# Layer norms with paired statistics buffers, and the feed-forward's first loads recorded ahead of its layer norm

### What does this kernel compute?

```python
x = x + attn_a(_layernorm(x), ...)   # 16 heads, rotary embedding, softmax, causal mask applied after it
x = x + ffn(_layernorm(x), ...)      # shared expert + 16 routed experts (top 4 of 16, 2 of 4 groups)
x = x + attn_b(_layernorm(x), ...)   # 16 heads, sliding window of 256, causal
x = x + ffn(_layernorm(x), ...)      # the same weights again

def _layernorm(x, axis=-1, eps=1e-5):
    m = jnp.mean(x, axis=axis, keepdims=True)
    v = jnp.var(x, axis=axis, keepdims=True)
    return (x - m) / jnp.sqrt(v + eps)
```

### What was edited?

In `emit_ln`, ScalarE casts each chunk straight into its place in `xn`, so that `lnbf` and its two slots go away; the squares and the sums read it there, and the normalised values are later written over it. The block's `m1`, `m2` and `m3` exist twice and alternate from block to block, and so do the PSUM banks (0 and 1, then 2 and 3). `m4` stays single. In the attention, `rp1` and `rp2` move to the other end of SBUF. The allocations of the feed-forward and its first loads (the constants, both `sgsu` buffers, `sd` 0 and `dw` 0) are recorded before the layer norm's instructions and not behind them; `eg0` moves to the upper end of SBUF and its load now waits for the layer norm, as that of `eg1` did.

```diff
     def emit_ln():
-        lnbf = ar_top("lnbf", (128, 2 * QCA), BF16)
         lnsq = ar_top("lnsq", (128, 2 * QCA), BF16)
-        m1 = ar_top("m1", (128, QCA), F32)
-        m2 = ar_top("m2", (128, QCA), F32)
-        m3 = ar_top("m3", (128, QCA), F32)
+        m1p = ar_top("m1", (128, 2 * QCA), F32)
+        m2p = ar_top("m2", (128, 2 * QCA), F32)
+        m3p = ar_top("m3", (128, 2 * QCA), F32)
         m4 = ar_top("m4", (128, QCA), F32)
         xin_tok = k.tok("dxin")
-        prev_last = None
+        prev_last = {0: None, 1: None}
         sq_war = {0: None, 1: None}
         mm_war = {0: None, 1: None}
         for qc in range(NQA):
             q0 = qc * QCA
+            par = qc % 2
+            m1 = m1p[:, par * QCA:(par + 1) * QCA]
+            m2 = m2p[:, par * QCA:(par + 1) * QCA]
+            m3 = m3p[:, par * QCA:(par + 1) * QCA]
+            pb0, pb1 = 2 * par, 2 * par + 1
             for ccx in range(CC):
                 slot = ccx % 2
                 war = mm_war.get(slot)
-                tb = k.op("s", lambda e, ccx=ccx, slot=slot, q0=q0:
-                          e.copy(lnbf[:, slot * QCA:(slot + 1) * QCA],
-                                 sb["x"][:, ccx * S + q0:ccx * S + q0 + QCA]),
-                          waits=[xin_tok, war, sq_war[slot]], inc="act")
-                tq = k.op("v", lambda e, slot=slot:
+                xnc = sb["xn"][:, ccx * S + q0:ccx * S + q0 + QCA]
+                tb = k.op("s", lambda e, ccx=ccx, q0=q0, xnc=xnc:
+                          e.copy(xnc, sb["x"][:, ccx * S + q0:ccx * S + q0 + QCA]),
+                          waits=[xin_tok], inc="act")
+                tq = k.op("v", lambda e, slot=slot, xnc=xnc:
                           e.tensor_mul(lnsq[:, slot * QCA:(slot + 1) * QCA],
-                                       lnbf[:, slot * QCA:(slot + 1) * QCA],
-                                       lnbf[:, slot * QCA:(slot + 1) * QCA]),
+                                       xnc, xnc),
                           waits=[tb, war], inc="vec")
                 sq_war[slot] = tq
-                k.mmw(0, lambda e, slot=slot, ccx=ccx:
-                      e.matmul(P[0][:], sb["ones_bf"][:],
-                               lnbf[:, slot * QCA:(slot + 1) * QCA],
+                k.mmw(pb0, lambda e, xnc=xnc, ccx=ccx, pb0=pb0:
+                      e.matmul(P[pb0][:], sb["ones_bf"][:], xnc,
                                start=(ccx == 0), stop=(ccx == CC - 1)),
                       waits=[tb], start=(ccx == 0), stop=(ccx == CC - 1))
-                mm_war[slot] = k.mmw(1, lambda e, slot=slot, ccx=ccx:
-                      e.matmul(P[1][:], sb["ones_bf"][:],
+                mm_war[slot] = k.mmw(pb1, lambda e, slot=slot, ccx=ccx, pb1=pb1:
+                      e.matmul(P[pb1][:], sb["ones_bf"][:],
                                lnsq[:, slot * QCA:(slot + 1) * QCA],
                                start=(ccx == 0), stop=(ccx == CC - 1)),
                       waits=[tq], start=(ccx == 0), stop=(ccx == CC - 1),
                       noinc="force")
-            t1 = k.prd("s", 0, lambda e: e.mul(m1[:], P[0][:], 1.0 / H), waits=[prev_last])
-            t2 = k.prd("s", 1, lambda e: e.mul(m2[:], P[1][:], 1.0 / H), waits=[prev_last])
-            t3 = k.op("v", lambda e: e.tensor_mul(m3[:], m1[:], m1[:]),
-                      waits=[t1, prev_last], inc="vec")
-            t4 = k.op("v", lambda e: e.tensor_sub(m2[:], m2[:], m3[:]), waits=[t2, t3], inc="vec")
-            t5 = k.op("s", lambda e: e.activation(m3[:], m2[:], AF.Ln, bias=sb["eps_sb"][:, 0:1]),
-                      waits=[t4], inc="act")
-            t6 = k.op("s", lambda e: e.activation(m2[:], m3[:], AF.Exp, scale=-0.5),
-                      waits=[t5], inc="act")
-            t7 = k.op("v", lambda e: e.tensor_mul(m3[:], m1[:], m2[:]), waits=[t6], inc="vec")
-            lastc = prev_last
+            pl = prev_last.get(par)
+            t1 = k.prd("s", pb0, lambda e, m1=m1, pb0=pb0: e.mul(m1, P[pb0][:], 1.0 / H),
+                       waits=[pl])
+            t2 = k.prd("s", pb1, lambda e, m2=m2, pb1=pb1: e.mul(m2, P[pb1][:], 1.0 / H),
+                       waits=[pl])
+            t3 = k.op("v", lambda e, m3=m3, m1=m1: e.tensor_mul(m3, m1, m1),
+                      waits=[t1, pl], inc="vec")
+            t4 = k.op("v", lambda e, m2=m2, m3=m3: e.tensor_sub(m2, m2, m3),
+                      waits=[t2, t3], inc="vec")
+            t5 = k.op("s", lambda e, m3=m3, m2=m2: e.activation(
+                m3, m2, AF.Ln, bias=sb["eps_sb"][:, 0:1]), waits=[t4], inc="act")
+            t6 = k.op("s", lambda e, m2=m2, m3=m3: e.activation(
+                m2, m3, AF.Exp, scale=-0.5), waits=[t5], inc="act")
+            t7 = k.op("v", lambda e, m3=m3, m1=m1, m2=m2: e.tensor_mul(m3, m1, m2),
+                      waits=[t6], inc="vec")
+            lastc = pl
+            m4_guard = k.tok("vec")
             for ccx in range(CC):
-                t8 = k.op("v", lambda e, ccx=ccx, q0=q0:
-                          e.tensor_mul(m4[:], sb["x"][:, ccx * S + q0:ccx * S + q0 + QCA], m2[:]),
-                          waits=[t6, lastc], inc="vec")
-                lastc = k.op("v", lambda e, ccx=ccx, q0=q0:
+                t8 = k.op("v", lambda e, ccx=ccx, q0=q0, m2=m2:
+                          e.tensor_mul(m4[:], sb["x"][:, ccx * S + q0:ccx * S + q0 + QCA], m2),
+                          waits=[t6, lastc, m4_guard], inc="vec")
+                lastc = k.op("v", lambda e, ccx=ccx, q0=q0, m3=m3:
                              e.tensor_sub(sb["xn"][:, ccx * S + q0:ccx * S + q0 + QCA],
-                                          m4[:], m3[:]),
+                                          m4[:], m3),
                              waits=[t7, t8], inc="vec")
+            prev_last[par] = lastc
             last = lastc
-            prev_last = last
         return last
...
+    def ffn_alloc_preload():
+        pre = {}
...
         k.dma("y", esel_sb[:], ap["esel"], "dcst")
         tcs = k.dma("y", cbias_sb[:], ap["cbias"], "dcst")
         trw = k.dma("g", rw_sb[:], ap["rwT"], "gcst")
         cast_done = k.tok("fcst")
+        pre["tl_sgsu"] = [k.dma("y", sgsu_sl[i][:], sc["sgsu"][i], f"fs{i}",
+                                waits=[cast_done]) for i in range(2)]
+        pre["tl_sd0"] = k.dma("y", sd_sl[0][:], sc["sd"][0], "fd0",
+                              waits=[cast_done])
+        pre["tl_dw0"] = k.dma("y", dw_sl[0][:], sc["dwcc"][0], "fw0",
+                              waits=[cast_done])
...
-                tl = k.dma("y", sgsu_sl[sl][:], sc["sgsu"][hc], f"fs{sl}",
-                           waits=[cast_done, sl_free[sl]])
+                if qc == 0 and hc < 2:
+                    tl = pre["tl_sgsu"][hc]
+                else:
+                    tl = k.dma("y", sgsu_sl[sl][:], sc["sgsu"][hc], f"fs{sl}",
+                               waits=[cast_done, sl_free[sl]])
...
                 tl = k.dma("y", eg_sl[sl][:], sc["expgu"][ee], f"fe{sl}",
-                           waits=[cast_done, ed_free[sl], ln_guard if sl == 1 else None])
+                           waits=[cast_done, ed_free[sl], ln_guard])
...
+            elif nxt is not None and nxt.startswith("ffn"):
+                pre = ffn_alloc_preload()
             emit_ln()
...
             elif nxt is not None and nxt.startswith("ffn"):
-                emit_ffn()
+                emit_ffn(pre)
```

More of the change, by code:

```diff
@@ L289, in ar_top @@
         off = (T[0] - nbytes) // align * align
-        assert off >= A[0], f"SBUF top-arena overflow at {name}"
+        assert off >= A[0], (
+            f"SBUF top-arena overflow at {name}: off={off} A={A[0]} short={A[0]-off}")
         T[0] = off
@@ L415, in attn_alloc_preload @@
         pre["wsl"] = [ar(f"w{i}", (128, 1024), BF16) for i in range(2 * nqk + 1)]
-        pre["rp1"] = ar("rp1", (128, QCA), F32)
-        pre["rp2"] = ar("rp2", (128, QCA), F32)
         pre["qsq"] = ar("qsq", (128, 2 * QCA), BF16)
@@ L468, in emit_attn @@
         pre["wo_sl"] = wo_sl
+        pre["rp1"] = ar_top("rp1", (128, QCA), F32)
+        pre["rp2"] = ar_top("rp2", (128, QCA), F32)
         selAB = pre["selAB"]
@@ L898, in emit_attn @@
         return tadd
-    def emit_ffn():
-        FLV = int(os.environ.get("FFN_LV", "5"))
+    def ffn_alloc_preload():
+        pre = {}
         esel_sb = ar("esel", (NE, NE * 128), BF16)
@@ L929, in emit_ffn @@
         dw_sl = [ar(f"dw{i}", (128, 4096), BF16) for i in range(2)]
[L930 to L933, removed]
+        eg_sl = []
         k.dma("y", esel_sb[:], ap["esel"], "dcst")
@@ L938, in emit_ffn @@
         cast_done = k.tok("fcst")
+        pre["tl_sgsu"] = [k.dma("y", sgsu_sl[i][:], sc["sgsu"][i], f"fs{i}",
[4 more added lines that the diff above has]
+                              waits=[cast_done])
+        for nm_ in ("esel_sb", "cbias_sb", "rw_sb", "comb_fm", "hh", "sco_fm",
+                    "scT", "sbT", "msk", "cnt", "ctm", "gs", "gct", "gtm", "gm",
```

(27 more changed lines are left out.)

### Where does the old version spend its time?

The page is one execution under the profiler, slowest core; times in us unless marked ns, Lnnn a source line. Parts: engine busy times, 40 slices in busy tenths (PEclk is TensorE's granted clock), DMA queues, the critical chain, the costliest instruction groups (busy, mean ns, idle before and its releaser), DMA issues.

```text
span 5895.5 us, 49192 instructions; the slowest of 8 cores (5846.7 to 5895.5 us)
## 1 busy us (share of the span) xinstructions
PE 4029.0 (68%) x17358; PEld 1573.2 (27%) x17616; DVE 1827.9 (31%) x2863; ACT 1228.2 (21%) x1494; POOL 10.0 (0%) x23
## 2 busy tenths in 40 slices
PE   0000477777777656898989875676664689898988
PEld 0000222222222122343434331222221234343433
DVE  0001534443333353212121225555555321212120
ACT  0000144444444511101010112333322100101010
POOL 0000000000000000000000000000000000000000
PEclk9999788888888877898999896888877899898977
DMA  9998000000000002343323320000000233332323
GB/s 131 127 111 114 3 16 10 10 1 10 10 2 1 4 20 72 115 137 121 135 106 134 111 108 6 6 11 9 5 8 16 86 118 136 114 137 109 138 91 150
DMA packets 73067, 404.67 MB, mean 69 GB/s; under 512 B 8416, under 2 KB 9056, under 8 KB 44416
## 3 DMA queue, kind: packets, MB, share of 16 engines
q1 hardware_dynamic: 70480, 342.72, 16.7%
q0 software_dynamic: 2352, 58.79, 8.8%
HBM read 451.87 MB, written 67.11 MB: 88 GB/s over the span
## 4 chain that ended last, share of the span: by engine, by line
PE 58%; DVE 17%; another core or an unknown queue 9%; issue 6%; ACT 6%; DMA 2%; DVEq 0%; POOL 0%; ACTq 0%; SPq 0%; POOLq 0%
PE PPa L1097 9%; PE PPb L1104 8%; PE P L1145 8%; ACT ebuf L730 4%; PE P L1134 4%; PE P L525 3%; PE PPa L1061 3%; PE PPb L1068 3%; PE P L780 3%; DVE nacc L581 2%; DVE dinv L831 2%; PE P L630 2%; DMA sgsu<-sgsu_bf 2%; PE P L536 2%
## 5 line engine op out<-in xcount | busy, mean ns | idle before, releaser
L1097 PE MATMUL PPa<-xn,eg 128*128 128x512 bf16 x2040 | 573.7, 432 | 0.5 <-issue 0.4
L1104 PE MATMUL PPb<-xn,eg 128*128 128x512 bf16 x1972 | 534.5, 412 | 7.2 <-issue 3.4
L730 ACT ACTIVATE ebuf<-PPa,bias_sb 128x1024 bf16<-128x1024 f32 x344 | 382.4, 1112 | 632.1 <-PE PPa L715 631.8
L367 PE MATMUL PPa<-lnbf,ones_bf 128*128 128x512 bf16 x125 | 63.7, 510 | 636.8 <-ACT lnbf L357 621.6
L1111 DVE TENSOR_TENSOR t2b<-silu_t,PPb 128x512 bf16<-128x512 bf16 x256 | 176.0, 688 | 928.2 <-PE PPb L1104 924.6
L1145 PE MATMUL P<-hh,dw 128*128 128x512 bf16 x2004 | 461.3, 386 | 2.5
L730 ACT ACTIVATE ebuf<-PPb,bias_sb 128x1024 bf16<-128x1024 f32 x344 | 381.9, 1110 | 101.0 <-PE PPb L715 92.4
L1109 ACT ACTIVATE silu_t<-PPa 128x512 bf16<-128x512 f32 x256 | 152.9, 597 | 1149.1 <-PE PPa L1097 1123.9
L525 PE MATMUL P<-xn,w 128*128 128x512 bf16 x972 | 269.4, 421 | 107.6 <-DVE nacc L581 33.9
L780 PE MATMUL P<-ebuf,zv 128*66 128x512 bf16 x480 | 206.0, 429 | 145.3 <-DVE aout L853 73.4
L1104 PEld LDWEIGHTS PPb<-xn,eg 128*128 128x128 bf16 x2048 | 220.1, 107 | 307.2 <-issue 135.6
(11 more groups left out here) (152 smaller groups left out, 4039.8 us busy)
## 6 DMA issues: line engine op xcount, KB each, us to landing
eg<-expgu_bf SPq DMA_DIRECT2D x128, 1024.0 KB, 5.0
sgsu<-sgsu_bf SPq DMA_DIRECT2D x128, 512.0 KB, 3.4
dw<-dwcc_bf SPq DMA_DIRECT2D x64, 1024.0 KB, 6.8
sd<-sd_bf SPq DMA_DIRECT2D x64, 512.0 KB, 4.4
expgu_bf<-expgu POOLq DMA_DIRECT2D x4, 4096.0 KB, 420.8
x<-xin SPq DMA_DIRECT2D x8, 1024.0 KB, 132.1
sgsu_bf<-sgsu POOLq DMA_DIRECT2D x1, 8192.0 KB, 289.7
dwcc_bf<-dwcc POOLq DMA_DIRECT2D x1, 8192.0 KB, 550.4
```

The costliest lines, as they stand in the source:

```text
L730: e.activation(dst, src, AF.Exp, bias=bias_ap[:, 0:1], scale=0.125),
L1097: e.matmul(P[pp][:], eg_sl[sl][:, (h2 * 8 + ccx) * 128:(h2 * 8 + ccx) * 128 + 128], sb["xn"][:, ccx * S + q0:ccx * S + q0 + QCA], start=(c ...
L1104: e.matmul(P[2 + pp][:], eg_sl[sl][:, 2048 + (h2 * 8 + ccx) * 128:2048 + (h2 * 8 + ccx) * 128 + 128], sb["xn"][:, ccx * S + q0:ccx * S + q ...
```

### How fast was the old version?

| | |
|---|---|
| timed executions | 5905.96 and 6304.61 us (median 6105.28) |
| profiled execution, its own time | 5897.01 us |
| its span (slowest core, core 6) | 5895.5 us |
| spans of the 8 cores | 5846.7 to 5895.5 us |
| granted TensorE clock, mean of core 6 | 0.874 of full speed |
| busy: TensorE / VectorE / ScalarE | 4029.0 / 1827.9 / 1228.2 us |
| first 560 us | weights are cast to bfloat16 in HBM; the other engines wait at a barrier |
| `xn` written by the layer norms (VectorE, 128 operations) | 88.6 us in all |
| squares of the layer norms (VectorE, 128 operations) | 53.3 us in all |
| first matmul group of the shared expert, idle before it for `sgsu` loads | 26.6 us |

### Did it help?

The kernel needs nearly the same time, 0.43% less.

The ratio to the kernel before is 0.9957, with a 95% interval of 0.9944 to 0.997. So the change saves 0.43%, about 25 us, between 18 and 33 us. The medians over all executions were 5984.9 us after (31 executions, 5840.46 to 6335.22) and 6028.81 us before (29, 5861.28 to 6354.21). In many executions of either kernel the cores of one die, sometimes of both, had a lower granted clock and took longer, so the ratio leaves these out, and all that follows compares cores 0 to 3, which ran at 0.88 in both profiles (the one after is of an execution of 5984.9 us, with 0.853 to 0.856 on cores 4 to 7).

The account below looks back on a forecast made before the run. VectorE was taken to set the layer norm's order, with TensorE's low clock the next limit once casts run ahead; about 15 us (11 to 21) saved from about 5900 us gave 5886 us, range 5855 to 5915 us.

Parts of the forecast that it names:

- the pairing can't overlap two blocks: Layer norm: paired buffers and banks can't move a block's statistics under the normalisation of the block before, given VectorE's program order.
- the early loads bring nothing: Feed-forward's first loads: no gain, since SyncE has no layer norm work and issued `sgsu` at 2117.28 us already.
- attention and feed-forward unchanged: Attention and feed-forward, nearly all of the time, were to stay as they are.
- The prediction's way to a slower kernel: Layer norm: ScalarE's casts slow 256 VectorE operations of 0.69 us by a tenth, costing 18 us; ends at about 5900 us.
- the size of the term: Layer norms: 0.8 us saved per later block, up to 1.5 us; with first blocks 11 to 21 us, about 15 us.
- 4 first ones at half of that: First block of each of four layer norms: saves half of a later block's 0.8 us (up to 1.5 us).
- the next limit: Layer norm blocks with all eight casts done ahead: TensorE at its low clock, matmuls following one another after 0.43 us.
- fourteen matmuls at 0.43 us, 6.0 us: Block's squares to sums: fourteen low-clock matmuls give 6.0 us; first square and last drain add about 0.8, making 6.8 us.
- the level: Whole kernel before the change: executions of about 5900 us, the base for the predicted 5886 us.
- within 2%: Whole kernel: time within 2% of before, chance 0.95; faster by over 2% 0.03, slower by over 2% 0.02.

### Why was the prediction wrong, and what was right in it?

**The cause.** The change saves 25 us because ScalarE's casts no longer wait for one of two slots to come free. Each of the four layer norms fell from 98.5-100.6 us to 93.1-94.1 us, 23.4 us in all (means of cores 0 to 3, as all sums in this part). The time that VectorE waited ahead of its squares shows where, here in the second layer norm of core 0 (groups by line: busy time, mean ns | idle before, and what ended it), first the kernel before, then the kernel after, then the kernel after with filler matmuls in TensorE's idle stretches:

```profile
L361 DVE TENSOR_TENSOR lnsq<-lnbf 128x512 bf16<-128x512 bf16 x32 | 13.3, 424 | 16.3 <-ACT lnbf L357 8.9 <-PE PPa L372 7.0
```

```profile
L366 DVE TENSOR_TENSOR lnsq<-xn 128x512 bf16<-128x512 bf16 x32 | 13.3, 424 | 9.5 <-PE PPb L375 5.2 <-PE PPa L375 2.8 <-ACT xn L363 0.9
```

```profile
L375 DVE TENSOR_TENSOR lnsq<-xn 128x512 bf16<-128x512 bf16 x32 | 13.3, 424 | 6.4 <-PE PPb L386 3.9 <-ACT xn L372 0.9 <-PE PPa L386 0.8
```

The wait for ScalarE's casts fell from 8.9 to 0.9 us. With the tiles and banks single again, and only the casts freed, the layer norms took 95.1, 93.4, 93.8 and 93.5 us, 21.8 of the 23.4 us; with the pairing alone they took 98.8 to 100.4 us, and the ratio was 1.0009 (0.9986 to 1.0031). So the pairing by itself brings nothing, and is at most 1.6 us of the gain.

**Right: the pairing can't overlap two blocks.** The prediction said that VectorE's squares stand behind the last normalising operation in program order, so that a second set of tiles and banks moves nothing. With the pairing alone the four layer norms took 398.4 us, against 397.6 us before.

**Right: the early loads bring nothing.** SyncE has no work in the layer norm, and issued `sgsu` at 2117.71 us right behind the barrier before the change, at 2115.19 us after it. With the loads kept and the old layer norm put back, the stretch from the first cast to the end took 5293.5 us, against 5291.5 us before. The first feed-forward was 4.7 us shorter in the kernel after, but took 1281.3 us with the loads alone, against 1282.0 us before. Of the 4.7 us, 2.3 us lie ahead of its first shared matmul and come with the new layer norm and not with the loads: the granted clock there was 0.588 instead of 0.559. In the second feed-forward the same stretch is 1.4 us longer, at 0.588 instead of 0.618. The prediction had attention and feed-forward unchanged, and the rest of the 4.7 us is within the scatter between cores (1279.5 to 1284.3 us before).

**Right: casts beside the normalisation cost VectorE nothing.** Its normalising operations stayed at 0.69 us with up to eight casts under them. The prediction's way to a slower kernel, operations a tenth longer and 18 us lost, didn't come about.

**Wrong: the size of the term.** A layer norm has one first block, right behind a barrier, and three later ones, each behind the normalisation of another. The prediction had 0.8 us saved in each of the 12 later blocks, up to 1.5 us where the clock rises midway, and half of that in each of the 4 first ones: 11.2 to 21 us, "about 15". Measured on cores 0 to 3, from the first square to the reading of the sums:

| | before | after | saved | forecast |
|---|---|---|---|---|
| 12 later blocks, each | 7.50 us | 6.25 us | 1.25 us | 0.8 us (up to 1.5) |
| 4 first blocks, each | 7.11 us | 4.81 us | 2.30 us | 0.4 us (up to 0.75) |
| all 16 | | | 24.2 us | 11.2 to 21 us, about 15 |

The seven operations between the sums and the normalisation gave back 0.13 us a block, the normalisation gained 0.08 us; with that it comes to 23.4.

The step of the sum that failed is "4 first ones at half of that"; the prediction gave no reason for the half. A first block gains most. In the second, third and fourth layer norm every matmul of the first block takes 0.38 us after the change: TensorE's clock is at the high one of its two levels (2.4 GHz), as it was before the change in most of these blocks, so that the ring of slots (cast, square, matmul and three hand-overs, 1.88 us for two chunks) was what held them. These three saved 2.45 us each. The first layer norm's, behind 560 us without a matmul, begins at the low level (1.2 GHz; matmuls of 0.63 us) and saved 1.86 us. In a later block the clock starts at the low level too, matmuls follow one another after 0.43 us, and TensorE soon is the next limit, as the prediction said. The same ring cost 7.1 and 7.5 us before the change, with the clock high and low; what was behind it differed, 4.8 and 6.25 us.

The second miss: fourteen matmuls at 0.43 us, 6.0 us. On average the matmuls at low clock end 4.9 us after the first sum of squares (2.9 to 5.8 us in the 48 later blocks of cores 0 to 3; on core 0 588.47 to 592.20 us in the second block) and the rest go at the high level, so that a later block took 6.25 us where the prediction had 6.8. With 66 matmuls that nothing reads put into each of TensorE's 12 idle stretches, a later block took 4.64 us (4.42 where no matmul was slow), and the layer norms 355.8 us in all instead of 374.2. So in the kernel after the low clock costs at least 1.6 us in each later block, 18.4 us in all.

The Trainium skill, "TensorE: Matmul & The Clock Gate", section "Back-to-back issue gap", gives N/1.2 ns at the low and N/2.4 + 2.5 ns at the high level as the gap of isolated matmuls, 427 and 216 ns for 512 columns. The trace has these distances, and in streams of matmuls with their weight loads: 0.43 us in the kernel before (588.06 to 588.49 us), 0.22 us in the run with fillers (11.38 us for 51). For such streams the same section of the Trainium skill has about 131 ns, which the 0.22 us contradict. The Trainium skill, in the section "HAM oscillation — how this bites in real kernels" of the same page, describes a kernel whose bursts of matmuls, with waits between them, each begin at the low clock. The later blocks here do as well, behind about 13 us without a matmul, and the fillers ended it in 39 of 48.

**Wrong: the level.** The other step that failed is the level from which the prediction subtracts, "executions of about 5900 us before". It had an execution of 5905.96 us and a profiled one of 5897.01 us, and set aside one of 6304.61 us. Neither the middle nor the low end of the executions lies there: the median of 29 was 6028.81 us, and the eleven fastest took 5861 to 5879 us. So the median after, 5984.9 us, lies above the range of 5855 to 5915 us, and the fastest, 5840.46 us, below it. The lower granted clock of some cores makes the difference: in the execution profiled after the change, cores 0 to 3 spanned 5823.5 to 5834.3 us at 0.882 to 0.883, and core 6 took 5983.1 us at 0.853. The profile before had the hint, with 5847 to 5859 us at 0.881 to 0.882 on cores 0 to 3 and 5895.5 us at 0.874 on core 6. What lowers the clock of these cores no run here tells; it happens with either kernel. The direction and "within 2%" held: the ratio of 0.9957 is a gain of 25 us where 11 to 21, about 15, were forecast.

### What carries over to other kernels?

Where engines hand chunks round a ring of few slots, take the ring's time from two starts of the same operation in the trace, and then ask for each block what limits it once the ring is gone; that next limit can differ from block to block while the ring's time hardly does (here 7.1 and 7.5 us with the ring, 4.8 and 6.25 us without). And take the level from which you subtract from many executions, or forecast the ratio: two executions of this kernel lay 6.7% apart. Writing an intermediate into the place of the final result, when that place is free and large enough, takes away a slot wait at no cost in memory. A second set of buffers brings nothing where an engine that works in order has the earlier block's work recorded ahead.

### What did the runs show of the hardware?

- Matmuls whose result nobody reads shortened the kernel: 66 around each of 12 normalisations took 18.4 us off the layer norms (374.2 to 355.8 us) and brought the ratio to the kernel before from 0.9957 (0.9944 to 0.997) to 0.9919 (0.99 to 0.9939), each measured in its own set of runs. In the block shown they fitted into the stretch: TensorE was idle for 1.75 us behind them. They didn't slow VectorE's operations either (0.69 us per normalising operation with and without them). They did not hold the clock everywhere: in 9 of 48 later blocks (cores 0 to 3) some matmuls were slow, and those blocks took 5.60 us and not 4.42.
- When the clock rises within a block varies from block to block, and the change did not move it: the first matmul at 0.38 us came 5.0 us after the first sum of squares on average before the change (3.6 to 6.3 us) and 4.9 us after it (2.9 to 5.8 us), over the 48 later blocks of cores 0 to 3 in one profile each.
- The new layer norm changed the granted clock of the stage behind it: 0.559 to 0.588 in the 58 us behind the second layer norm (2.3 us gained) and 0.618 to 0.588 behind the fourth (1.4 us lost), the same in all three kernels with the new layer norm. Why it fell out so no run here tells.
